# Four buffers in the last stage, token rows renumbered for 2 KB loads, and 71 expert blocks in a mixture-of-experts layer on one core

## What was changed

There are three edits.

- **Four buffers in the last stage.** `yv`, `acc`, `mv3`, `r3`, `nb3` and `o_sb` get four buffers in place of two, `st3` two in place of one. SP's step i issues the loads of item i+3 (in place of i+1), so they wait for DVE to have read item i-1, and four items' loads stand ahead of all waits. DVE's second sum and POOL's first operation wait for ACT's work on the item four back in place of two back. POOL gets a wait of its own, for its own last operation on the item before (`ve3` and `mr3` still have one buffer).
- **Token numbers.** Within each group of 512 tokens, partition p of tile t gets row 4 p + t instead of 128 t + p. Four results of one partition then lie together in `y_scratch`, and the load of `yv` reads 2 KB in one piece where it read four pieces of 512 B. The store to the output is as it was. The load of `xb` takes rows 2 p and 2 p + 1 to partition p, 1056 B in one piece, instead of rows p and 128 + p.
- **71 blocks.** `BLOCKS` loses one, as eight queues with 64 x 256 rows in all never fill more than 71 blocks. `in_fours` takes a count that is no multiple of four.

```diff
@@ in_fours @@
-    if first < count // 4 - 1:
-        with eng.Fori(first, count // 4 - 1) as j:
+    last = (count - 1) // 4
+    if first < last:
+        with eng.Fori(first, last) as j:
...
-    for i in range(count - 4, count + after):
+    for i in range(4 * last, count + after):
@@ build @@
-    BLOCKS = 2 * TOKENS // BLOCK + EXPERTS
+    BLOCKS = 2 * TOKENS // BLOCK + EXPERTS - 1
...
-    y_t = y_d.rearrange("(k n t p) d -> n p k t d", k=2, n=NB // 2, p=P)
+    y_t = y_d.rearrange("(k n p t) d -> n p k t d", k=2, n=NB // 2, p=P)
...
-        yv = sb("yv", [P, 2, 2, RT, D])
+        yv = sb("yv", [P, 4, 2, RT, D])
         acc1 = sb("acc1", [P, RT, D])
-        acc = sb("acc", [P, 2, RT, D])
-        st3 = sb("st3", [P, RT, 6])
-        mv3 = sb("mv3", [P, 2, RT, 2])
+        acc = sb("acc", [P, 4, RT, D])
+        st3 = sb("st3", [P, 2, RT, 6])
+        mv3 = sb("mv3", [P, 4, RT, 2])
...
-        o_sb = sb("o_sb", [P, 2, RT, D])
+        o_sb = sb("o_sb", [P, 4, RT, D])
@@ sync @@
-                    sp.dma_start(xb[:, p], queue_d[bass.ds(row, BLOCK), :].rearrange("(m p) d -> p m d", p=P)
+                    sp.dma_start(xb[:, p], queue_d[bass.ds(row, BLOCK), :].rearrange("(p m) d -> p m d", p=P)
...
-                c, p = i.shift(1), i.shift(1).parity
+                c, p = i.shift(3), i.shift(3).slot
                 if c.exists():
-                    wait(sp, fin_dve, c.n(FIN, 2 - 2 * FIN))
+                    wait(sp, fin_dve, c.n(FIN, 2 - 4 * FIN))
...
-            in_fours(sp, NB // 2, step, before=2, after=1)
+            in_fours(sp, NB // 2, step, before=3, after=1)
@@ gpsimd @@
-            ramp(rows_all[:, :, D], [[P, TILES]], by_row=1)
+            ramp(rows_all[:, :, D].rearrange("p (n t) -> p n t", t=2 * QT), [[2 * T, NB // 2], [1, 2 * QT]], by_row=2 * QT)
...
-                    wait(pool, fin_act, c.n(RT, -RT))
+                    wait(pool, fin_act, c.n(RT, -3 * RT))
+                    wait(pool, fin_pool, c.n(4))
@@ scalar @@
-                    wait(act, o_out[p], c.uses() - 16)
+                    wait(act, o_out[p], c.uses(ring=4) - 16)
@@ vector @@
-                wait(dve, yv_in[p], c.uses(32))
-                wait(dve, fin_dve, c.n(FIN, -1))
+                wait(dve, yv_in[p], c.uses(32, ring=4))
+                wait(dve, fin_dve, c.n(FIN, 2 - FIN))
...
-                wait(dve, fin_act, c.n(RT, -RT))
+                wait(dve, fin_act, c.n(RT, -3 * RT))
...
+                wait(dve, fin_pool, c.n(4, -12))
```

More of the change, by code:

```diff
@@ L272, in build @@
                  "down_done y_read y_scaled dest_done y_sent0 y_sent1 y_sent2 y_sent3 "
-                 "yv_in0 yv_in1 fin_dve fin_pool fin_act o_out0 o_out1").split()
+                 "yv_in0 yv_in1 yv_in2 yv_in3 fin_dve fin_pool fin_act o_out0 o_out1 o_out2 o_out3").split()
         S = {n: sem(n) for n in names}
@@ L278, in build @@
         y_sent = [S[f"y_sent{i}"] for i in range(4)]
-        yv_in = [S["yv_in0"], S["yv_in1"]]
-        o_out = [S["o_out0"], S["o_out1"]]
+        yv_in = [S[f"yv_in{i}"] for i in range(4)]
+        o_out = [S[f"o_out{i}"] for i in range(4)]
         w_in = [S[f"w_in{i}"] for i in range(5)]
@@ L433, in _ @@
             for p in range(4):
-                sp.wait_ge(y_sent[p], 32 * BLOCKS // 4)
+                sp.wait_ge(y_sent[p], 32 * ((BLOCKS + 3 - p) // 4))
             def step(i):
-                c, p = i.shift(1), i.shift(1).parity
+                c, p = i.shift(3), i.shift(3).slot
                 if c.exists():
-                    wait(sp, fin_dve, c.n(FIN, 2 - 2 * FIN))
+                    wait(sp, fin_dve, c.n(FIN, 2 - 4 * FIN))
                     for k in range(2):
                         sp.dma_start(yv[:, p, k], y_t[c.n(1)][:, k]).then_inc(yv_in[p], 16)
-                c, p = i.shift(-1), i.shift(-1).parity
+                c, p = i.shift(-1), i.shift(-1).slot
                 if c.exists():
@@ L445, in step @@
                     sp.dma_start(pair_t[c.n(1)], o_sb[:, p]).then_inc(o_out[p], 16)
-            in_fours(sp, NB // 2, step, before=2, after=1)
-            for p in range(2):
-                sp.wait_ge(o_out[p], 16 * NB // 4)
+            in_fours(sp, NB // 2, step, before=3, after=1)
+            for p in range(4):
+                sp.wait_ge(o_out[p], 16 * NB // 8)
         @block.gpsimd
@@ L1026, in step @@
             def step(i):
-                c, p = i, i.parity
+                c, p = i, i.slot
                 if c.exists():
                     wait(act, fin_pool, c.n(4, 4))
-                    wait(act, o_out[p], c.uses() - 16)
+                    wait(act, o_out[p], c.uses(ring=4) - 16)
                     for t in range(RT):
@@ L1399, in step @@
                 wait(dve, fin_dve, c.n(FIN, 2))
+                wait(dve, fin_pool, c.n(4, -12))
                 for t in range(RT):
-                    v.bn_stats(st3[:, t], acc[:, p, t]).then_inc(fin_dve, 1)
+                    v.bn_stats(st3[:, i.parity, t], acc[:, p, t]).then_inc(fin_dve, 1)
                 wait_apart(dve, fin_dve, c.n(FIN, 2 + RT), S["apart_dve"])
                 for t in range(RT):
-                    v.bn_aggr(mv3[:, p, t], st3[:, t]).then_inc(fin_dve, 1)
+                    v.bn_aggr(mv3[:, p, t], st3[:, i.parity, t]).then_inc(fin_dve, 1)
             in_fours(dve, NB // 2, step, before=0, after=0)
```

9 lines of the change are left out of this document (4 added, 5 removed).

## The computation

```python
def _L0_ffn_ref(x, g1, be1, mix_w, mix_b, g2, be2, router_w, w1, b1, w2, b2):
    res = x
    n = layer_norm(x, g1, be1)
    x = res + n + (n @ mix_w + mix_b)
    res = x
    n = layer_norm(x, g2, be2)
    flat = n.reshape(-1, D)
    probs = jax.nn.softmax(flat @ router_w, axis=-1)
    topw, topi = jax.lax.top_k(probs, TOP_K)                  # two of eight experts
    combine = jnp.sum(jax.nn.one_hot(topi, E, dtype=flat.dtype) * topw[..., None], axis=1)
    h = jax.nn.silu(jnp.einsum('td,edf->tef', flat, w1) + b1)
    y = jnp.einsum('tef,efd->ted', h, w2) + b2
    out = jnp.einsum('te,ted->td', combine, y)
    return res + out.reshape(B, S, D)
x = _layernorm(x + _L0_attn_ref(x, ...), axis=-1)
x = _layernorm(x + _L0_ffn_ref(x, ...), axis=-1)              # the last stage ends this line
```

## Where the time went without the edit

| stretch, us | what runs | PE busy | DVE busy | ACT busy | POOL busy | clock of PE, share of full | DMA share |
|---|---|---|---|---|---|---|---|
| 0 to 544 | setup, attention, routing | 456.15 | 406.35 | 326.68 | 313.60 | 0.93 | 0.23 |
| 544 to 553 | first block is filled in | 6.04 | 2.64 | 5.52 | 0.00 | 0.50 | 0.31 |
| 553 to 797 | blocks | 243.66 | 171.85 | 165.46 | 135.66 | 1.00 | 0.26 |
| 797 to 804 | last scatters | 0.00 | 0.86 | 0.00 | 4.41 | 0.63 | 0.02 |
| 804 to 879 | last sums | 0.00 | 42.20 | 26.33 | 34.49 | 0.50 | 0.58 |

### One profiled run, no edit

One profiled execution on the slowest core, in us unless ns is written; L12 is line 12 of the kernel. 1 busy time (PEld: TensorE's weight loads), 2 busy tenths in 40 slices (PEclk: granted clock), 3 DMA queues, 4 the chain that ended last, 5 costly groups with the idle time before them and its releaser, 6 DMA issues.

```text
span 879.1 us, 28861 instructions
## 1 busy us (share of the span) xinstructions
PE 705.9 (80%) x8257; PEld 626.1 (71%) x8258; DVE 623.9 (71%) x2224; ACT 524.0 (60%) x1295; POOL 488.2 (56%) x715
## 2 busy tenths in 40 slices
PE   5799999998899999989896731999999999992000
PEld 4677877776787777777785730999999999992000
DVE  2347678887889888898877675667767767774564
ACT  1456776766677677767675130776767667660343
POOL 2002345766677777777667565355555555554544
PEclk9989999999999999999999555999999999996555
DMA  5002333412121211212121113222222222222564
GB/s 126 19 27 61 100 86 88 120 49 71 49 66 47 69 56 56 65 50 71 46 56 58 38 44 105 63 73 80 70 73 81 76 69 74 73 67 77 172 187 143
DMA packets 99787, 65.99 MB, mean 75 GB/s; under 512 B 20114, under 2 KB 90361, under 8 KB 99720
## 3 DMA queue, kind: packets, MB, share of 16 engines
q1 hardware_dynamic: 91016, 48.09, 20.2%
q0 software_dynamic: 8704, 17.06, 5.9%
HBM read 41.18 MB, written 24.97 MB: 75 GB/s over the span
## 4 chain that ended last, share of the span: by engine, by line
PE 43%; DVE 21%; issue 13%; DMA 11%; POOL 4%; SPq 4%; ACT 3%; DVEq 1%; POOLq 0%; ACTq 0%
PE bank L897 14%; DMA rec_bc<-recips_scratch 4%; PE scores L886 4%; PE scores L885 4%; PE scores L887 4%; DMA recips_scratch<-recips 3%; PE bank L689 3%; SPq L390 3%; DMA yv<-y_scratch 2%; DVE negm L1080 2%; PE bank L873 2%; PE scores L664 2%; PE bank L730 2%; PE bank L704 2%; POOL queue_scratch L517 2%
## 5 line engine op out<-in xcount | busy, mean ns | idle before, releaser
L591 POOL DMA_INDIRECT y_scratch<-yb,dest x144 | 140.1, 973 | 120.7 <-DVE gate_b L1360 94.4
L1013 ACT ACTIVATE hT<-scores,b_cur 128x256 f32<-128x256 f32 x288 | 113.2, 475 | 75.5 <-PE scores L887 75.5
L933 ACT ACTIVATE probsT<-bank 128x512 f32<-128x512 f32 x192 | 113.2, 608 | 50.6 <-PE bank L689 50.0
L897 PE MATMUL bank<-w_sb,hT 128*128 x1152 | 140.2, 275 | 0.0
L897 PEld LDWEIGHTS bank<-w_sb,hT 128*128 128x128 f32 x1152 | 134.2, 192 | 0.0
L689 PE MATMUL bank<-ident,diff 128*128 128x128 f32 x768 | 118.6, 285 | 1.2 <-ACT ys L959 1.2
L943 ACT ACTIVATE diff<-scores,negm 128x256 f32<-128x256 f32 (+1 forms) x256 | 87.0, 430 | 30.5 <-DVE negm L1080 30.0
L1079 DVE TENSOR_REDUCE negm<-scores 128x4 f32<-128x1024 f32 x64 | 78.1, 1221 | 33.1 <-PE scores L674 31.5
L689 PEld LDWEIGHTS bank<-ident,diff 128*128 128x128 f32 x768 | 85.2, 143 | 21.1 <-issue 13.1
L561 POOL TENSOR_TENSOR cen<-a_sb,mv 128x256 f32<-128x256 f32 x29 | 17.9, 616 | 129.7 <-DVE mv L1125 123.6
L885 PE MATMUL scores<-zT_hi,w_cur 128*128 128x256 f32 x288 | 87.7, 305 | 0.0
(11 more groups left out here) (206 smaller groups left out, 1785.2 us busy)
## 6 DMA issues: line engine op xcount, KB each, us to landing
xb<-queue_scratch SPq DMA_DIRECT2D x72, 132.0 KB, 2.2
rec_bc<-recips_scratch SPq DMA_DIRECT2D x128, 64.0 KB
yv<-y_scratch SPq DMA_DIRECT2D x32, 256.0 KB, 3.2
xq<-in_L_attn_x SPq DMA_DIRECT2D x32, 128.0 KB
xr<-in_L_attn_x SPq DMA_DIRECT2D x32, 128.0 KB
w_sb<-in_L_ffn_w SPq DMA_DIRECT2D x16, 256.0 KB, 3.0
out<-o_sb SPq DMA_DIRECT2D x16, 256.0 KB, 2.2
y_scratch<-yb,dest POOLq DMA_INDIRECT x144
```

The source lines that it names most:

```text
L591: pool.indirect_dma_start(out=y_d, out_offset=bass.IndirectOffsetOnAxis(ap=dest[:, p, m:m + 1], axis=0), in_=yb[:, p, m, :], in_offset=Non ...
L897: ins = mm(bank[4 + p][:, m * P:(m + 1) * P], hT[:, p, f, m * P:(m + 1) * P], w2_sb[:, bass.ds(e, 1), f, :].rearrange("p e d -> p (e d)"), ...
L933: nc.scalar.activation(probsT[:, g, f].rearrange("p r k -> p (r k)"), ring(f"f{f}", g, c)[:], ACT.Exp).then_inc(exp_done, 1)
L1013: nc.scalar.activation(hT[:, p, f, :], bank[2 * p + f // 2][:, (f % 2) * BLOCK:(f % 2 + 1) * BLOCK], ACT.Silu, bias=b1_cur[:, p, f:f + 1]) ...
```

## On the chip

New time over old: 0.9745, so faster.

| | median us | lowest to highest | runs |
|---|---|---|---|
| before | 880.3 | 879.72 to 882.47 | 4 |
| after | 856.84 | 855.12 to 860.97 | 4 |

The ratio is 0.9745, 95% interval 0.9711 to 0.9779: 2.2 to 2.9% less time. The profiled execution of the changed kernel took 855.12 us and has a span of 853.0 us, 26.1 us less than the 879.1 us before. Four points in the timelines cut both spans into parts: SP's first issue of an `xb` load, its first issue of a `yv` load, DVE's first sum of item 1 and of item 16.

The account below looks back on a forecast made before the run. A tail no single engine fills, its loads held by a turn of load, DVE, POOL, ACT, bounds the kernel. First sum at 804.0 us, 3.05 us to POOL, fifteen items at 3.05, then the end: 859.4 us span, 860.6 median, range 857.4 to 868.

Parts of the forecast that it names:

- case 2: Last stage: DVE sets the pace at 2.90 us an item, 858.4 us, up to 860; chance 25%.
- The turn: Last stage: load, DVE, POOL, ACT take 12.2 us, paid every 3 items before, every 5 with four buffers, 2.44 us an item.
- POOL's pace: Last stage: POOL's operations, waits and stretching by DVE's sums make 3.05 us an item; ends 2.90 and 3.61 us.
- case 1: Last stage: POOL sets the pace at 3.0 to 3.25 us an item, 860 to 863.6 us, point 860.6; chance 45%.
- DVE's pace: Last stage: DVE takes 2.90 us an item where two items follow each other without a wait.
- The end: Last item: POOL and ACT take 2.29 + 1.65 us, then 2.68 us for the last store to the span's end.
- 71 blocks: Blocks stage: removing one block takes off 3.42 us, TensorE's period; 2.6 us if POOL's scatter backlog sets it.
- 2 KB pieces: Last stage: larger `yv` loads take 0.3 us off the first item's wait, ends nothing and 0.42 us; otherwise off the path.
- The port: Last stage: DVE's sums and POOL's operations shut each other out of SBUF, up to 3.64 us an item; chance 18%.
- case 3: Last stage: the port slows both DVE and POOL, 3.25 to 3.64 us an item, 863.6 to 869.5 us; chance 18%.
- The slower case: Blocks stage: scatters to rows 2 KB apart lengthen blocks and starve TensorE, 884 us at 3.75 us a block; chance 2%.
- What the new profile would show: Signs: block period 3.42 us, first sum at 804.0 us, little DVE idle for loads, POOL's mean sum over 2.2 us.

Follow-up runs that it names:

- loads one and two ahead: Changed kernel with its four buffers, SP issuing loads one item ahead (874.66 us) or two ahead (860.1 us) in place of three.
- ACT's negation: Changed kernel with POOL's fourth operation, the negation, moved to ACT; 858.21 us, 2.837 us an item.
- the self wait: Changed kernel with DVE's first sum waiting for all ten of DVE's operations on the item before; 857.96 us, 3.025 us an item.
- the next sum first: Changed kernel with POOL's negation on ACT and DVE's first sum of the next item moved between statistics and aggregation; 851.98 us, 2.605 us an item.
- the operands in PSUM: Changed kernel with each of DVE's two last-stage sums taking one operand from PSUM; 854.01 us, one run, 2.793 us an item.

## Looking back

### Why the prediction was right, and where it was not

The direction and the place held: the tail was set by a turn of load, DVE, POOL and ACT paid every three items, and the loads moved ahead of SP's wait took it off. The size was 23.5 us against 19.7 forecast. The forecast's own case, the likeliest at 45%, did not happen; case 2, at 25%, did. The median even lies 0.6 us below the range, where the prediction had left 5% for a first stage that shifts, and the first stage of the profiled pair did shift, by 4.05 us. Without it the pair differs by 22.0 us, and case 2's sum had 21.9; that this agrees so well is luck, as its items were 0.9 us too long and its end 1.2 us too short.

- **The turn** held: 12.2 us by the prediction, 12.1 and 12.7 us by the kernels with loads one and two ahead. At every five items it is below DVE's pace, and in both traces of the changed kernel DVE waited for no load after the first.
- **POOL's pace**, 3.05 us an item, is the step that failed. The prediction took POOL's loss to grow with the share of time that DVE's sums fill, 0.60 us an item; it was 0.42 us (2.118 against 1.70). The operations do not meet the sums at random. An operation that is held up ends at a fixed distance behind a sum, so POOL is put in step with DVE, and in most items after that the same operation meets the same sum (L611, 14 of 16 times). This was named as the argument against case 1, and it is what happened. The kernel with ACT's negation shows that POOL's work does not set the pace, and those with the self wait and with the next sum first that it moves with DVE's.
- **DVE's pace**, 2.90 us in case 2, was mis-sized: 2.79 us. The diff loosened DVE's wait on its own work from all but the last operation of the item before to its second sum. The prediction did not price that line; by the timelines it is worth 0.11 us an item, 1.7 us in all.
- Case 2 thus happened, at 2.79 in place of 2.90 us, with one item of 3.29 us at the loop's turn: 15 x 2.839 us. From 4.104 us that is 19.0 us, where the forecast had 15.8.
- **The end** came 1.07 us later instead of 0.2 us earlier. DVE finished its variances, and POOL began the last item 1.28 us after them (845.01 and 846.29 us), because its queue of operations had grown at the start; the sum had POOL one step behind DVE.
- **71 blocks**: 3.42 us was kept for the term, with the end of 2.6 us, as the backlog was thought to move with the blocks; it measured 2.86 us (3.67 us in the first pair of traces). The backlog does not move: it begins at the same time and is two scatters shorter, so the end of 2.6 us was nearer.
- **2 KB pieces**: 0.3 us on the first load, measured about 0.4 us. That they are off the path in the steady stretch held, but by less than was said: the DMA work of an item is 2.56 us and not 2.21, as a packet of 2 KB took 98 ns in that traffic, where the prediction took over 83 ns from twelve lone packets, and one of 512 B 32 ns. The smallest transfer for line rate, 512 B by the Trainium skill, DMA: Bandwidth & Descriptors, § Specifications, would have given no gain. The traces differ from it: one packet of 2 KB took 94 ns against 115 for four of 512 B at the first loads, and 98 against 115 in the full stream.
- **The port.** Of case 3, that DVE and POOL shut each other out, nothing came: the first sum's mean is 680 ns and the second's 692, no more than the 693 ns of before, and no sum that began while an operation of POOL ran took more than 0.69 us. The 0.05 us an item that went with the operands in PSUM are the one sign that DVE may have lost something to POOL.
- **The slower case** did not show: no kernel with scattered rows 2 KB apart had a longer block period; the second products of two blocks in the changed kernel start at 641.11 and 644.53 us, 3.42 us apart.
- **What the new profile would show**: the block period and the idle before L1395 were as said. The signs did not tell case 1 from case 2, though: POOL showed its own waits of about 0.2 us, named for case 1, and not the waits for DVE named for case 2, while its mean sum of 2.118 us stayed under the 2.2 us of case 1. The experiments had to decide. The first sum stands at 799.53 us, and at 803.6 us if the first stage's 4.05 us are added back, against 804.0. The sign named for case 1, DVE waiting for ACT before L1399, is absent.

Against the profiled pair the sum was 6.4 us short (853.0 us of span, 859.4 forecast): 4.05 us in the first stage, 15 x 0.21 = 3.2 us in the items and 0.4 us in the blocks and the first load on one side, 1.2 us at the end on the other. Against the medians it was 3.8 us short.

### What to carry to other kernels

Count how many items lie between an issue and the wait that stands ahead of it on the same queue: a chain through several engines is divided by that number, and more buffers bring nothing until the issues move ahead of the wait. When two engines run at one pace and neither idles, the profile cannot say which sets it, and the chain of waits may name the wrong one; shorten the suspect's work and see whether the pace moves. And a pipeline's backlog may be tied to a place in the code and not to the number of items: an item taken off its end then gives back the time of the engine that works the backlog off. Read every line of a diff for the waits that it loosens, also those on an engine's own results, and price them.

### What was not expected of the hardware

- A short operation of POOL that begins inside a DVE sum with two operands in SBUF ends 0.06 to 0.10 us after that sum (L605, L609, L611), and the longer L607 0.90 us after it, which puts POOL in step with DVE. A sum that begins while L607 runs costs it nothing (1.04 us, 11 times in the changed kernel). With one operand of the sum in PSUM nothing is stretched (L607 in the same position 1.04 against 1.35 us).
- A wait of DVE for its own last results is not free, though they come from the same engine in order: 0.11 us an item for nine of ten operations, 0.19 us for all ten. Filling the gaps with independent work of the next item brought undisturbed items from 2.79 down to 2.36 us.
- 2 KB packets took 83 ns with little else under way, 94 ns at the first loads and 98 ns in a stream that kept the DMA engines 90.2% busy; four packets of 512 B took 115 ns in both of the last two.
- Nearly the same first stage took from 537.80 to 544.16 us in different executions.
